# Eight row buffers, VectorE's normalisation at the end of its slot, and TensorE's down product between gate and up

## The chip, the core and the metric

The kernel runs on one NeuronCore of a Trainium2 chip. The metric is the time of one execution on the device in microseconds (us); the time of a kernel is the median of several runs. The engines are TensorE (PE in the rows; PEld is its weight load), VectorE (DVE), ScalarE (ACT), GpSimd (POOL) and SyncE (SP, which here only issues DMAs). Each has its own instruction queue and works through it in order; semaphores tie the queues together.

## The reference, cut to what matters

The input is 16 batches of 512 tokens with 128 features. The reference is one pre-norm transformer layer in float32:

```
x = x + attention(layernorm(x))      # one head of width 128, scores below the diagonal masked
x = x + moe(layernorm(x))
# moe, per token: sigmoid router over 4 groups, best group taken; its 2 experts weighted
#   gate = silu(x @ gate_w[e])       # 128 -> 256
#   up   = x @ up_w[e]               # 128 -> 256
#   out += w[e] * ((gate * up) @ down_w[e])   # 256 -> 128
```

Each token goes through the two experts of one of four groups, so the kernel sorts the 8192 tokens by group.

## The kernel before

**Two stages.** In the first 176 us attention runs batch by batch, and each finished token row (128 features, norm figures, two expert weights, token number: 136 floats) is scattered by GpSimd into a table in DRAM, sorted by group. The second stage, which the change is about, works through that table in 35 slots of 256 rows each (`SLOTS`). All rows of a slot belong to one group. The last pieces of attention (batches 14 and 15) are woven into the first slots by functions called `tail(s)`, which run on each engine right after its part of slot s. Slot tables for the last 18 slots are also made there, up to slot 12.

**One slot s, engine by engine.** Each engine runs its own `step2(s)`, for s from -1 on:

- SyncE: `load_rows(s)` (line 373) fetches the slot's 256 rows into `rowin[s % R2]`, one DMA of 136 KB. There are `R2 = 5` such buffers, and as many output buffers `outb`. From slot 5 on SyncE waits, before it issues the load, until the two output DMAs of slot s-5 have landed (`out_sent`, line 371). The queue is in order.
- VectorE: `hide(s,0)`, `lower_rows(s+1)`, `normalise(s+2)`, `finish(s-1)`, `hide(s,1)`. `normalise` (line 1164) waits for the rows of slot s+2 and writes `yn` in two instructions. `lower_rows` (line 1169) makes the low part `yl` of the transposed rows. `hide(s,h)` (line 1177) multiplies Silu(gate) of expert h by up, after TensorE's up product. `finish(s-1)` (two instructions `outx`, line 1182, two `outb`, line 1189) reads the down product of slot s-1 from PSUM.
- TensorE: gate and up of expert 0, `transpose_rows(s+1)` (line 1448, needs `yn` of s+1), `down(s-1)` (line 1479, 16 matmuls, needs both `hid` of s-1), gate and up of expert 1. A gate or an up product is six matmuls (lines 1456 to 1458, twice each): float32 is made from a rounded and a low part.
- ScalarE: Silu of each gate product (line 651) and `yh`, the rounded rows (line 645).
- GpSimd: `fetch_weights(s+3)` (line 507) gathers the slot's gate and up weights, 1 MB, into one of three buffers once the up products of slot s are done; where the group is the same as three slots earlier it moves nothing. Then `send(s)` (line 515): two indirect DMAs of `outb` to the output, after `finish(s)`. About 1.3 us of GpSimd's queue each.

**The join of the stages.** On TensorE `transpose_x2(n15)` (line 1323) follows slot 0, waits for `yl` of slot 1 (it overwrites the same PSUM bank), and `transpose_rows(2)` waits in turn until ScalarE has copied its result. `logits(n15)` (line 1337) follows slot 2 and waits for VectorE's `position_of_pick(n14)`. On VectorE `new_x(n15)` (line 784) precedes slot 0 and waits for the scatter of batch 12, whose row buffer it reuses.

Of the kernel before, what the change touches and what calls it, by code (L numbers as in the profile page):

```python
# [42 lines left out]
def preln_attention_moe_kernel(nc, x_d, w_d, macro_d, micro_d, gate_d, up_d, down_d, out_d):  # L43
# [19 lines left out]
    SLOTS = T // PAIR + G - 1  # L63
    ROWS = G * REGION + (G - 1) * PAIR
    R1 = 3
    R2 = 5
    R3 = 3


# [12 lines left out]
    with ctx:  # L82
        def sb(name, shape, dt=F32):
            return ctx.enter_context(nc.sbuf_tensor(name, shape, dt))

        def sem(name):
            return ctx.enter_context(nc.semaphore(name))
# [101 lines left out]

        rowin = [sb(f"rowin{r}", [P, 2, RW]) for r in range(R2)]  # L190
        yn = [sb(f"yn{r}", [P, 2, D]) for r in range(2)]
# [5 lines left out]
        outx = sb("outx", [P, 2, D])  # L197
        outb = [sb(f"outb{r}", [P, 2, D]) for r in range(R2)]

# [76 lines left out]

        rows_in = [sem(f"rows_in{r}") for r in range(R2)]
        yn_done = sem("yn_done")
        yT_ready = sem("yT_ready")
        yh_done = sem("yh_done")  # L280
        yl_done = sem("yl_done")
# [6 lines left out]
        out_done = sem("out_done")  # L288
        out_sent = [sem(f"out_sent{r}") for r in range(R2)]

# [18 lines left out]
        def live(k, late):  # L309
            return not isinstance(k.trip, int) or 0 <= k.off - late < B  # L310


        def expert_steps(eng, step, tail):
            for s in range(-1, TAIL_SLOTS):
                step(Turn(R2, 0, s))
                tail(s)
            for s in range(TAIL_SLOTS, SLOTS + 2):
                step(Turn(R2, 0, s))

        def slot_live(s, late):  # L320
            return 0 <= s.off - late < SLOTS
# [226 lines left out]
        def _(act):  # L548
# [21 lines left out]
            def copy_x2T(n):  # L570
                act.wait_ge(x2T_ready, n.count(1, 1))
                nc.scalar.activation(x2T[:, :], ps_tr[:, :], ACT.Copy).then_inc(x2T_done, 1)

            def exp_logits(n):
                act.wait_ge(log_scaled, n.count(1, 1))
                if n.has(1):
                    act.wait_ge(picked, (n - 1).count(PICK, 1))
                nc.scalar.activation(elog[:, :, :], slog[:, :, :], ACT.Exp, scale=-1.0).then_inc(exp_done, 1)
# [82 lines left out]
            def tail(s):  # L661
                if s == -1:
                    exp_logits(n14)
                    act.wait_ge(consts, N_CONST)

                    nc.scalar.activation(silu_first[:, :], ones[:, 0:1], ACT.Silu)
                if s == 0:
                    copy_x2T(n15)
                if s == 3:
                    exp_logits(n15)  # L670
# [5 lines left out]
        def _(dve):  # L676
# [481 lines left out]
            def normalise(n):  # L1158
                dve.wait_ge(rows_in[n.buf], n.round * 16 + 16)
                if n.has(2):  # L1160
                    dve.wait_ge(yT_ready, (n - 2).count(1, 1))
                rt = rowin[n.buf]
                for i in range(2):
                    nc.vector.tensor_scalar(yn[n.off % 2][:, i, :], rt[:, i, 0:D], rt[:, i, NEGMEAN:NEGMEAN + 1],  # L1164
                                            rt[:, i, RSTD:RSTD + 1], ALU.add, ALU.mult).then_inc(yn_done, 1)

            def lower_rows(n):
                dve.wait_ge(yh_done, n.count(1, 1))
                nc.vector.tensor_tensor(yl[n.off % 2][:, :], ps_y[:, 0:PAIR], yh[n.off % 2][:, :].bitcast(F32),
                                        ALU.subtract).then_inc(yl_done, 1)  # L1170

            def hide(s, h):
                dve.wait_ge(silu_done, s.count(2, h + 1))
                dve.wait_ge(u_ready, s.count(2, h + 1))
                if s.has(2):
                    dve.wait_ge(y_ready, (s - 2).count(2, 2))
                nc.vector.tensor_tensor(hid[s.off % 2][h][:, :], act_g[h][:, :], ps_u[h][:, :], ALU.mult).then_inc(h_done, 1)  # L1177
# [53 lines left out]
            def step2(s):  # L1231
                if slot_live(s, 0):
                    hide(s, 0)
                if slot_live(s, -1):
                    lower_rows(s + 1)
                if slot_live(s, -2):
                    normalise(s + 2)
                if slot_live(s, 1):
                    finish(s - 1)
                if slot_live(s, 0):  # L1240
                    hide(s, 1)

            expert_steps(dve, step2, tail)

        @block.tensor
        def _(pe):
# [67 lines left out]
            def transpose_x2(n):  # L1314
                pe.wait_ge(x1_step, n.count(X1, X1))
                if live(n, -3):
                    pe.wait_ge(xT_done, (n + 3).count(1, 1))
                else:
                    pe.wait_ge(x2T_done, n.count(1, 0))
                if n.off == B - 1:  # L1320
                    pe.wait_ge(yl_done, 2)
                for i in range(NT):
                    last = nc.tensor.transpose(ps_tr[:, i * P:(i + 1) * P], row[n.buf][:, i, 0:D], ident[:, :])
                last.then_inc(x2T_ready, 1)
# [44 lines left out]
            def attend(n):  # L1369
                pe.wait_ge(z_done, n.count(1, 1))  # L1370
                if live(n, -2):
                    pe.wait_ge(q_done, (n + 2).count(1, 1))
                else:
                    pe.wait_ge(x1_step, (n - 1).count(X1, X1))
                for i in range(NT):
                    last = nc.tensor.matmul(ps_o[:, i * D:(i + 1) * D], zT[:, i * P:(i + 1) * P],  # L1376
                                            wqkv[:, 2 * D:3 * D], start=True, stop=True)
                last.then_inc(o_ready, 1)
# [62 lines left out]
            def transpose_rows(n):  # L1441
                pe.wait_ge(yn_done, n.count(2, 2))
                if n.has(1):
                    pe.wait_ge(yl_done, n.count(1, 0))
                if n.off == 2:
                    pe.wait_ge(x2T_done, B)
                for i in range(2):
                    last = nc.tensor.transpose(ps_y[:, i * P:(i + 1) * P], yn[n.off % 2][:, i, :], ident[:, :])
                last.then_inc(yT_ready, 1)

            def product(s, h, v, out, done):
                w, hi, lo = wst[s.off % R3], yh[s.off % 2], yl[s.off % 2]
                for c in range(2):
                    at = v * EF + (2 * h + c) * P
                    o = out[:, c * PAIR:(c + 1) * PAIR]
                    nc.tensor.matmul(o, w[:, 0, at:at + P], hi[:, :], start=True, stop=False)  # L1456
                    nc.tensor.matmul(o, w[:, 1, at:at + P], hi[:, :], start=False, stop=False)  # L1457
                    last = nc.tensor.matmul(o, w[:, 0, at:at + P], lo[:, :], start=False, stop=True)  # L1458
                last.then_inc(done, 1)

            def gate_up(s, h):
                if s.has(1):
                    pe.wait_ge(silu_done, (s - 1).count(2, h + 1))
                product(s, h, 0, ps_g[h], g_ready)
                if s.has(1):
                    pe.wait_ge(h_done, (s - 1).count(2, h + 1))
                product(s, h, 1, ps_u[h], u_ready)
# [17 lines left out]
            def step2(s):  # L1485
                if slot_live(s, 0):
                    pe.wait_ge(yl_done, s.count(1, 1))
                    pe.wait_ge(w_fetched[s.off % R3], s.off // R3 * 16 + 16)
                    gate_up(s, 0)
                if slot_live(s, -1):  # L1490
                    transpose_rows(s + 1)
                if slot_live(s, 1):
                    down(s - 1)
                if slot_live(s, 0):
                    gate_up(s, 1)

            def tail(s):
                if s == -1:
                    logits(n14)
                    attend(n15)  # L1500
                    pe.wait_ge(s_masked, B * NT)
                if s == 0:
                    transpose_x2(n15)
                if s == 1:
                    positions(n14)
                if s == 2:
                    logits(n15)
                if s == 5:
                    positions(n15)
                if s == 7:  # L1510
                    count_all()
                if s == 12:
                    pe.wait_ge(table, TABLE)
                    nc.tensor.matmul(ps_index[:, FIRST:SLOTS], ones[:, :], wanted[:, FIRST:SLOTS], start=True,
                                     stop=True).then_inc(index_ready, 1)
# [28 lines left out]
```

## Time and profile before

| | us |
|---|---|
| median of 3 runs | 398.24 (398.18 to 401.17) |
| the profiled execution, its own time | 403.63 |
| its span, first to last instruction | 401.8 |
| attention, up to the first gate product | 175.9 |
| 35 slots, to the end of the last up product | 207.7 |
| last down product, finish and output | 18.2 |

Busy over the span: TensorE 350.3 us (87%), VectorE 276.7 (69%), ScalarE 188.6 (47%), GpSimd 251.0 (62%). The page's 40 slices show TensorE at 9 or more tenths through attention and at 7 to 9 through the slots. Matmuls are pipelined and their modelled ends overlap, so a slot is better read by the starts of its matmuls: a slot begins with its first line 1456. The profiled execution is 5.4 us longer than the median of the runs.

### The profile page before, as it was taken

What the parts mean: (1) busy time and instruction counts of PE and PEld (TensorE: products, weight loads), DVE (VectorE), ACT (ScalarE), POOL (GpSimd) and SP (SyncE); (2) the same over time, 40 slices, a digit from 0 to 9 for tenths busy, and PEclk for the clock granted to TensorE, in tenths of its full rate; (3) what the DMA queues carried; (4) which work ended last, traced back from release to release, by engine and by line L of the source; (5) the groups of instructions that cost most, each with busy time, mean ns of one, the idle gap of its engine ahead of it and who ended that gap; (6) DMA issues with size and microseconds to landing.
All of it is one profiled execution on the core that took longest, in us unless ns stands there. A gap on an engine that the chain in (4) does not pass through costs nothing.

```text
span 401.8 us, 8696 instructions
## 1 busy us (share of the span) xinstructions
PE 350.3 (87%) x2514; PEld 298.3 (74%) x2514; DVE 276.7 (69%) x1321; ACT 188.6 (47%) x481; POOL 251.0 (62%) x273
## 2 busy tenths in 40 slices
PE   5889999999999999777898989898979979998830
PEld 4567677677777777667898988887969879998830
DVE  3768998999999889848667676554545556646620
ACT  3688788788778876542252232222312232322200
POOL 5466788888888877772737776553636546566330
PEclk9999999999999999998899999998989999999995
DMA  8774652222222110480246463665627662562000
GB/s 203 231 258 167 201 184 82 81 82 82 81 86 76 56 55 30 129 326 14 56 174 230 165 232 120 235 209 157 233 62 249 240 230 78 180 220 56 25 16 0
DMA packets 43375, 56.18 MB, mean 140 GB/s; under 512 B 6328, under 2 KB 37689, under 8 KB 39745
## 3 DMA queue, kind: packets, MB, share of 16 engines
q0 software_dynamic: 9328, 33.84, 24.0%
q1 hardware_dynamic: 33184, 21.58, 17.8%
q8 instruction: 22, 0.36, 0.4%
q10 hardware_dynamic: 816, 0.20, 0.3%
q14 instruction: 25, 0.20, 0.1%
HBM read 53.31 MB, written 14.21 MB: 168 GB/s over the span
## 4 chain that ended last, share of the span: by engine, by line
PE 52%; DMA 13%; issue 10%; DVE 10%; POOL 6%; ACT 3%; SPq 2%; POOLq 0%; DVEq 0%; ACTq 0%
PE bank L1479 10%; PE bank L1309 6%; DMA rowin<-sorted_rows 6%; PE bank L1289 6%; DMA out_dram<-outb,rowin 4%; PE bank L1456 4%; PE bank L1457 4%; PE bank L1458 4%; PE bank L1301 3%; PE bank L1376 3%; POOL sorted_rows L445 3%; PE bank L1359 3%; PE bank L1337 2%; DVE hid L1177 2%; DMA sorted_rows<-row,place 2%
## 5 line engine op out<-in xcount | busy, mean ns | idle before, releaser
L515 POOL DMA_INDIRECT out_dram<-outb,rowin x70 | 69.5, 994 | 85.1 <-DVE outb L1189 66.9
L651 ACT ACTIVATE act_g<-bank 128x512 f32<-128x512 f32 x70 | 42.0, 599 | 129.5 <-PE bank L1458 129.5
L1479 PE MATMUL bank<-wd,hid 128*128 x560 | 75.2, 290 | 18.0 <-DVE hid L1177 14.7
L1479 PEld LDWEIGHTS bank<-wd,hid 128*128 128x128 f32 x560 | 69.1, 201 | 24.5 <-issue 24.5
L1456 PE MATMUL bank<-yh,wst 128*128 128x256 f32 x280 | 83.3, 298 | 0.2 <-issue 0.2
L1457 PE MATMUL bank<-yh,wst 128*128 128x256 f32 x280 | 79.6, 284 | 0.0
L1458 PE MATMUL bank<-yl,wst 128*128 128x256 f32 x280 | 79.5, 284 | 0.0
L445 POOL DMA_INDIRECT sorted_rows<-row,place x64 | 63.5, 992 | 17.8 <-issue 17.2
L1177 DVE TENSOR_TENSOR hid<-act_g,bank 128x512 f32<-128x512 f32 x70 | 47.4, 684 | 24.4 <-ACT act_g L651 12.2
L1456 PEld LDWEIGHTS bank<-yh,wst 128*128 128x128 f32 x280 | 54.0, 193 | 0.4 <-issue 0.4
L1457 PEld LDWEIGHTS bank<-yh,wst 128*128 128x128 f32 x280 | 53.9, 192 | 0.0
L1458 PEld LDWEIGHTS bank<-yl,wst 128*128 128x128 f32 x280 | 53.8, 192 | 0.0
L1164 DVE TENSOR_SCALAR yn<-rowin 128x128 f32<-128x128 f32 x70 | 21.3, 350 | 42.8 <-DMA rowin<-sorted_rows 42.7
L1309 PE MATMUL bank<-probsT,xn 128*128 128x512 f32 (+3 forms) x128 | 46.1, 442 | 0.4 <-ACT probsT L568 0.4
L1289 PE MATMUL bank<-xnT,qT 128*128 128x512 f32 (+3 forms) x128 | 45.3, 436 | 0.8 <-ACT qT L605 0.7
L507 POOL DMA_INDIRECT wst<-split_weights,wrow x35 | 36.6, 1045 | 10.6 <-issue 10.6
L568 ACT ACTIVATE probsT<-bank 128x512 f32<-128x512 f32 (+1 forms) x64 | 27.8, 436 | 20.2 <-PE bank L1301 19.0
L561 ACT ACTIVATE probs<-negs,negmax 128x512 f32<-128x512 f32 (+1 forms) x64 | 35.7, 558 | 1.5 <-DVE negmax L700 1.3
L692 DVE TENSOR_SCALAR zmask<-bank 128x512 f32<-128x512 f32 (+1 forms) x64 | 31.1, 486 | 3.7 <-PE bank L1291 2.7
L1182 DVE SCALAR_TENSOR_TENSOR outx<-bank,rowin 128x128 f32<-128x128 f32 x70 | 22.4, 346 | 13.5 <-PE bank L1479 13.5
L700 DVE CUSTOM_DVE_ANT_0 negs<-bank,zmask 128x512 f32<-128x512 f32 (+1 forms) x64 | 30.5, 477 | 0.1
L1301 PEld LDWEIGHTS bank<-ident,probs 128*128 128x128 f32 x160 | 19.2, 141 | 14.9 <-issue 9.8
(169 smaller groups left out, 657.6 us busy)
## 6 DMA issues: line engine op xcount, KB each, us to landing
rowin<-sorted_rows SPq DMA_DIRECT2D x35, 136.0 KB, 3.7
xin<-in_L_attn_x_dram SPq DMA_DIRECT2D x16, 256.0 KB, 2.9
xres<-in_L_attn_x_dram SPq DMA_DIRECT2D x16, 256.0 KB
split_weights<-wst SPq DMA_DIRECT2D x4, 1024.0 KB, 5.2
out_dram<-outb,rowin POOLq DMA_INDIRECT x70, 2.7
wgu<-in_L_ffn_gate_w_dram SPq DMA_DIRECT2D x4, 256.0 KB, 4.0
wgu<-in_L_ffn_up_w_dram SPq DMA_DIRECT2D x4, 256.0 KB, 4.3
wd<-in_L_ffn_down_w_dram SPq DMA_DIRECT2D x4, 256.0 KB, 5.0
```

Of the source, the lines that this page charges most:

```text
L445: nc.gpsimd.indirect_dma_start(out=scratch, out_offset=bass.IndirectOffsetOnAxis(ap=place[n.buf][:, i:i + 1], axis=0), in_=row[n.buf][:, i ...
L507: nc.gpsimd.indirect_dma_start(out=wst[s.off % R3][:, :, :].rearrange("p v f -> p (v f)").bitcast(F32), out_offset=None, in_=wsplit, in_of ...
L515: nc.gpsimd.indirect_dma_start(out=out_d.rearrange("b s d -> (b s) d"), out_offset=bass.IndirectOffsetOnAxis(ap=rowin[s.buf][:, i, TOKEN:T ...
L561: nc.scalar.activation(probs[n.buf][:, OFF[i]:OFF[i] + WIDTH[i]], negs[i % 2][:, 0:WIDTH[i]], ACT.Exp, bias=negmax[n.buf][:, i:i + 1], sca ...
L651: nc.scalar.activation(act_g[h][:, :], ps_g[h][:, :], ACT.Silu).then_inc(silu_done, 1)
L1177: nc.vector.tensor_tensor(hid[s.off % 2][h][:, :], act_g[h][:, :], ps_u[h][:, :], ALU.mult).then_inc(h_done, 1)
L1289: nc.tensor.matmul(ps_s[i % 2][:, 0:WIDTH[i]], qT[n.buf][:, i * P:(i + 1) * P], xnT[n.buf][:, i * P:S], start=True, stop=False)
L1309: mm = nc.tensor.matmul(ps_z[:, 0:(j + 1) * P], xn[n.buf][:, j, :], probsT[m][:, 0:(j + 1) * P], start=m == 0, stop=m == NT - 1)
L1456: nc.tensor.matmul(o, w[:, 0, at:at + P], hi[:, :], start=True, stop=False)
L1457: nc.tensor.matmul(o, w[:, 1, at:at + P], hi[:, :], start=False, stop=False)
L1458: last = nc.tensor.matmul(o, w[:, 0, at:at + P], lo[:, :], start=False, stop=True)
L1479: last = nc.tensor.matmul(ps_out[i][:, e * D:(e + 1) * D], hid[n.off % 2][e][:, (c % 2) * PAIR + i * P:(c % 2) * PAIR + (i + 1) * P], wd[: ...
```

## The change

Four edits, all in the second stage:

1. `R2` goes from 5 to 8: eight row buffers and eight output buffers, so the load of slot s waits for the output of slot s-8.
2. On VectorE `normalise(s+2)` moves from the middle of the slot to its end, behind `finish(s-1)` and `hide(s,1)`.
3. On TensorE `gate_up` is split in `gate` and `up`, and the second expert's gate product comes ahead of `down(s-1)`, its up product behind it.
4. `transpose_x2(n15)` on TensorE and `copy_x2T(n15)` on ScalarE go one slot later, with their two waits.

```diff
-    R2 = 5
+    R2 = 8
@@ ScalarE, tail
-                if s == 0:
+                if s == 1:
                     copy_x2T(n15)
@@ VectorE, step2
                     hide(s, 0)
                 if slot_live(s, -1):
                     lower_rows(s + 1)
-                if slot_live(s, -2):
-                    normalise(s + 2)
                 if slot_live(s, 1):
                     finish(s - 1)
                 if slot_live(s, 0):
                     hide(s, 1)
+                if slot_live(s, -2):
+                    normalise(s + 2)
@@ TensorE, transpose_x2 and transpose_rows
                 if n.off == B - 1:
-                    pe.wait_ge(yl_done, 2)
+                    pe.wait_ge(yl_done, 3)
...
-                if n.off == 2:
+                if n.off == 3:
                     pe.wait_ge(x2T_done, B)
@@ TensorE, products
-            def gate_up(s, h):
+            def gate(s, h):
                 if s.has(1):
                     pe.wait_ge(silu_done, (s - 1).count(2, h + 1))
                 product(s, h, 0, ps_g[h], g_ready)
+
+            def up(s, h):
                 if s.has(1):
                     pe.wait_ge(h_done, (s - 1).count(2, h + 1))
                 product(s, h, 1, ps_u[h], u_ready)
@@ TensorE, step2
-                    gate_up(s, 0)
+                    gate(s, 0)
+                    up(s, 0)
                 if slot_live(s, -1):
                     transpose_rows(s + 1)
+                if slot_live(s, 0):
+                    gate(s, 1)
                 if slot_live(s, 1):
                     down(s - 1)
                 if slot_live(s, 0):
-                    gate_up(s, 1)
+                    up(s, 1)
@@ TensorE, tail
-                if s == 0:
+                if s == 1:
                     transpose_x2(n15)
-                if s == 1:
                     positions(n14)
```

## Rows read from the trace of the kernel before

**Rows 1.** Timeline of PE: start us, us, operation; first matmul of slots 4 and 34.

```profile
204.41 0.28 PE L1456 MATMUL bank<-yh,wst 128*128 128x256 f32 x1
...
378.40 0.28 PE L1456 MATMUL bank<-yh,wst 128*128 128x256 f32 x1
```

**Rows 2.** Timeline of PE, slot 27 and the start of slot 28.

```profile
340.21 0.28 PE L1456 MATMUL bank<-yh,wst 128*128 128x256 f32 x1
...
341.63 0.38 PE L1448 MATMUL bank<-ident,yn 128*128 128x128 f32 x2
341.94 2.05 PE L1479 MATMUL bank<-wd,hid 128*128 x16
343.74 0.37 PE L1456 MATMUL bank<-yh,wst 128*128 128x256 f32 x1
...
344.53 0.28 PE L1456 MATMUL bank<-yh,wst 128*128 128x256 f32 x1
...
345.23 0.28 PE L1456 MATMUL bank<-yh,wst 128*128 128x256 f32 x1
```

**Rows 3.** Waits after 190 us: us in total, times, longest.

```profile
DVE yn L1164 <- DMA rowin<-sorted_rows: 42.7, 22, 4.5
...
PE bank L1479 <- DVE hid L1177: 14.7, 11, 2.0
```

**Rows 4.** Timeline of all engines, slot 19; in brackets idle time before, and its releaser.

```profile
293.47 0.60 DVE L1164 TENSOR_SCALAR yn<-rowin 128x128 f32<-128x128 f32 x2 [4.46 <-DMA rowin<-sorted_rows]
...
294.12 0.44 PE L1448 MATMUL bank<-ident,yn 128*128 128x128 f32 x2 [0.72 <-DVE yn L1164]
...
294.50 0.60 DVE L1189 SCALAR_TENSOR_TENSOR outb<-bank,rowin,outx 128x128 f32<-128x128 f32 x2
...
295.02 1.27 DVE L1177 TENSOR_TENSOR hid<-act_g,bank 128x512 f32<-128x512 f32 x2
...
296.58 3.49 PE L1479 MATMUL bank<-wd,hid 128*128 x16 [2.02 <-DVE hid L1177]
```

**Rows 5.** Windows: length, busy PE PEld DVE ACT POOL, PE clock share, DMA.

```profile
293.00:303.00 10.00, 7.26 (x47) 6.83 (x46) 5.59 (x16) 1.91 (x4) 4.04 (x4) 0.83 0.33 117
```

**Rows 6.** Waits of SyncE's queue after 150 us.

```profile
SPq L372 <- DMA out_dram<-outb,rowin: 159.7, 29, 25.2
```

**Rows 7.** DMA issues after 164 us; the last number is the median us to landing.

```profile
rowin<-sorted_rows SPq DMA_DIRECT2D x35, 136.0 KB, 3.7
out_dram<-outb,rowin POOLq DMA_INDIRECT x70, 2.7
wst<-split_weights,wrow POOLq DMA_INDIRECT x35, 5.7
```

**Rows 8.** Timeline of DVE, slot 27.

```profile
342.82 0.60 DVE L1164 TENSOR_SCALAR yn<-rowin 128x128 f32<-128x128 f32 x2
...
344.02 0.35 DVE L1182 SCALAR_TENSOR_TENSOR outx<-bank,rowin 128x128 f32<-128x128 f32 x1 [0.34 <-PE bank L1479]
344.29 0.60 DVE L1189 SCALAR_TENSOR_TENSOR outb<-bank,rowin,outx 128x128 f32<-128x128 f32 x2
345.49 0.69 DVE L1177 TENSOR_TENSOR hid<-act_g,bank 128x512 f32<-128x512 f32 x1 [0.60 <-ACT act_g L651]
```

**Rows 9.** Timeline of POOL, the sends of slot 26 and the next weight fetch.

```profile
345.68 1.01 POOL L515 DMA_INDIRECT out_dram<-outb,rowin  x1 [1.35 <-DVE outb L1189]
...
348.29 1.05 POOL L507 DMA_INDIRECT wst<-split_weights,wrow  x1 [0.30 <-issue]
```

**Rows 10.** Waits from 163 to 206 us, where the stages join.

```profile
DVE row L784 <- DMA sorted_rows<-row,place: 4.2, 1, 4.2
...
PE bank L1323 <- DVE yl L1169: 4.0, 1, 4.0
...
PE bank L1337 <- DVE posm L680: 1.7, 1, 1.7
```

**Rows 11.** DMA from 170 to 182 us.

```profile
DMA packets 1409, 3.67 MB, mean 306 GB/s; under 512 B 208, under 2 KB 959, under 8 KB 1071
```

## Prediction

> **What bounds the kernel now.** Attention is not touched, so I read only what follows 176 us. First the timeline of TensorE: between the first matmuls of slots 4 and 34 lie 173.99 us [rows 1], 30 slots of 5.80 us each. Then one slot in which TensorE never pauses, slot 27 [rows 2]: 340.21 to 345.23, 5.02 us. It is made of gate and up of expert 0 (1.42 us to the transposes), two transposes (0.31), down (1.80), gate (0.79, its first matmul slow to start behind another kind) and up (0.70). So the 30 slots hold 30 x 5.02 = 150.6 us of TensorE's work and 23.4 us of something else, and the kernel is bound by TensorE only in its best slots.
>
> The table of waits says what the rest is [rows 3]: VectorE waits 42.7 us in 22 places for the rows that `normalise` reads, and TensorE 14.7 us for `hid`. The timeline of slot 19 joins the two [rows 4]: `normalise` starts at 293.47 after 4.46 us without rows; in VectorE's queue `finish` and `hide(18,1)` stand behind it; TensorE has done its transposes and waits for `hid` until 296.58. It is paid twice: the sixteen down matmuls then take 3.49 us against 2.05 in slot 27 [rows 2, 4], and the granted clock over these 10 us is 0.83 [rows 5], so TensorE spent part of them at 1.2 instead of 2.4 GHz.
>
> Why are the rows late? SyncE's queue waits 159.7 us in 29 places for output DMAs [rows 6]: no load starts before the output five slots earlier has landed. From slot 27: the sends of slot 26 start at 345.68 and, half-way to the fetch at 348.29, at about 347.0 [rows 9]. The second lands 2.7 us later and a load takes 3.7 [rows 7]: 353.4, or 13.2 us after the start of slot 27 (340.21). These rows, of slot 31, are read in slot 29, two slots on, at the place that `normalise` has in slot 27, 342.82 [rows 8], 2.6 us into the slot: 10.0 + 2.6 = 12.6 us. The load is late by half a microsecond even in the median.
>
> **The change part by part.** My sum is made against the profiled execution's own 403.63 us, which is 5.39 above the median of the runs, 398.24.
>
> *Eight buffers.* The load of slot s now waits for slot s-8. By the same steps rows arrive 13.2 us after a slot start and are wanted five slots later, at over 25 us. The lead is some 12 us, more than any of the waits (4.5 at most, [rows 3]). I take all 23.4 us of excess as gone: -23.4, and put back below what has other causes. Bound from the other side: the row wait is at least the 14.7 us that TensorE was seen to wait for `hid` in this stretch [rows 3].
>
> *Price at the start.* SyncE issues eight loads before slot 0 instead of five: 3 x 136 KB = 0.42 MB more, while DMA moves 306 GB/s [rows 11]: 1.4 us. VectorE waits there 4.2 us for the scatter of batch 12, and TensorE behind it 4.0 us for `yl` [rows 10], so a delay of that scatter is a delay of slot 1. Bounds 0 (the loads are served after the scatter) and 1.4; I take 1.4, since the traffic of all queues ends in the same window. The Trainium skill (DMA: Bandwidth & Descriptors, Queues, rings and completion order) says that each DMA engine takes turns between its queues packet by packet; by that the extra loads do take their share out of the weight fetches and scatters, which is the 1.4; served in order of issue they would cost 0.
>
> *Normalise last.* This is where I expect a new wait. Take N as the start of the next slot. `hide(s,1)` can start when up is done: 345.49 with N = 345.23, so N+0.26 [rows 2, 8]. It is also behind `finish`. In slot 27 the second `outx` starts 0.28 after TensorE left down (344.02 against 343.74, [rows 2, 8]), the `outb` follow 0.27 later [rows 8], `hid` 0.52 after them (294.50 to 295.02, [rows 4]): 1.07 after down. In the new order only up (0.79 behind down) follows, so that is N+0.28: both agree. One `hid` occupies 0.60 of the queue (half of 1.27 for two, less the overlap, [rows 4]), so `normalise` starts at N+0.88, ends its two instructions 0.60 later and releases the transposes 0.05 after that (293.47 to 294.12 is 0.65, [rows 4]): N+1.53. TensorE would like to start them at N+1.42. So 0.11 us, and some 0.05 more, since the pair of transposes takes 0.44 after a wait against 0.38 without one [rows 2, 4]: 0.15 per slot, 30 x 0.15 = +4.5. Bounds: 0 (if any step is a tenth shorter) and 0.35 (one more such hand-over of 0.2), so 0 to 10.5.
>
> *Gate before down.* `down(s-1)` waits for `hide(s-1,1)`, done at N+0.28+0.69 = N+0.97. In slot 27 down starts at N+1.73 [rows 2], in the new order at about N+2.5: the cover grows from 0.76 to 1.5 us. TensorE's work is the same 24 + 2 + 16 matmuls; one slow start after a change of kind more, at down to up, and one less between down and gate: 0. What is later is `finish`, by the 0.70 of the product that now stands ahead of down instead of behind it; who waits for it are `send` and, behind it in GpSimd's queue, the weight fetch. Before, the fetch for slot s+3 goes out 3.06 us after the start of slot s+1 (348.29 against 345.23, [rows 2, 9]) and lands 5.7 later [rows 7], at 8.8 of the 10.0 us to its use. After, at 3.76 + 5.7 = 9.5 of 10.3: hidden, with 0.8 us to spare in place of 1.2.
>
> *Transposes of batch 15 one slot later.* The wait of 4.0 us in front of them [rows 10] is really for VectorE, stuck behind the scatter; gate of slot 1 needs `yl` of slot 1 just as well and will wait in their place: 0. `logits(n15)` waits for `position_of_pick(n14)`, which on VectorE now comes after a `normalise` of 0.6 us more: the 1.7 of [rows 10] becomes 2.3, +0.6.
>
> *What stays.* Not all excess of the 30 slots is rows; the smaller pieces of attention in slots 4 to 12 have waits of their own. I leave 0.8 us (bounds 0 and 23.4 - 14.7 = 8.7, [rows 3]); nearer the low end, since 22 of the slots show a row wait.
>
> Sum: 403.63 - 23.4 + 1.4 + 4.5 + 0.6 + 0.8 = 387.5. What of the 5.39 us between profile and median comes along? If it is rows late in that one execution, it is gone in both: 387.5 is then also the median. If it lies elsewhere, the median is 382.1. I take the middle: **385 us**.
>
> **The rivals.**
>
> *A. As summed*, 382 to 388 by the offset alone, 379 to 391 with the bounds of the transposes' wait. For it: the new lead of 12 us. Against: five small durations decide 0.15 us.
>
> *B. The weights become the bound.* Fetch latency L and the 3.76 us from slot start to issue (3.06 + 0.70) must fit in two slots: a slot is at least (3.76 + L)/2. At the median 5.7 that is 4.7, no bound; at L = 7, which denser DMA could bring, 5.4 us: 30 x 0.38 = 11.4 in place of 4.5, so 392.
>
> *C. The load still comes late* for reasons of DMA, and the change only does half of what it says: 12 us more than A, 397, which is no change. Against it: the median landing of 3.7 us [rows 7] is far below the lead.
>
> *D. Slower: TensorE waits for `normalise` in every slot.* VectorE's chain `finish`, `hide`, `normalise` is now in series with the transposes. Place: line 1448; price: 30 times the wait. It decides from (23.4 - 2.8)/30 = 0.69 us per slot; at 0.9 the profiled sum is 410, the median about 407. For it: the chain has no slack by my own reckoning. Against: I would have to be wrong by four times the wait, and a TensorE that waits also moves N, so that the wait doesn't feed on itself.
>
> *E. No wait at all* at the transposes: 4.5 less, 380.
>
> **How the numbers follow.** About 1% (4 us) is what a measurement of this kernel can tell from no change. Chances: A 0.58, B 0.14, C 0.08, D 0.08, E 0.12. The predicted time is A's, 385. The range: 378 (E with its offset) to 394 (B with its offset) leaves out C and D and little else. Faster by over 1%: A, E, B, 0.84; within 1%: most of C, 0.08; slower: D, 0.08.
>
> **What would show it.** Right: SyncE's wait on `out_sent` no longer followed by a wait of `yn` for rows (42.7 us down to a few); 30 slots of about 5.2 us; a clock near full through the slots; small waits of about 0.1 to 0.2 us at line 1448 for `yn` in most slots; TensorE's wait for `hid` at line 1479 gone; the wait in front of slot 1 longer by about 1.4 us. Wrong: waits at line 1456 for the weight fetch (B); waits at line 1164 for rows (C); waits of over 0.5 us at line 1448 (D).

## Result and profile after

The changed kernel takes 385.27 us (median; 382.71 to 386.94), the kernel before 399.71 us (398.18 to 401.64): a ratio of 0.963, 95% interval 0.958 to 0.968. The forecast was 385. The profiled execution of the changed kernel took 383.86 us itself, 1.4 under its median, with a span of 382.0.

The page of the changed kernel (busy time of TensorE, its granted clock in 40 slices, and two of its costliest groups):

```profile
span 382.0 us, 8695 instructions
...
PE 346.1 (91%) x2514; PEld 297.1 (78%) x2514; DVE 279.5 (73%) x1321; ACT 188.3 (49%) x481; POOL 250.7 (66%) x273
...
PEclk9999999999999999998969999999999999999995
...
L1456 PE MATMUL bank<-yh,wst 128*128 128x256 f32 x280 | 86.5, 309 | 5.0 <-issue 3.7
...
L1481 PE MATMUL bank<-wd,hid 128*128 x560 | 69.3, 277 | 1.7 <-DVE hid L1177 1.7
```

Its waits after 190 us (us in total, times, longest):

```profile
POOL out_dram L515 <- DVE outb L1189: 43.9, 25, 6.3
...
PE bank L1456 <- issue: 3.7, 3, 1.8
PEld bank L1448 <- DVE yn L1164: 2.6, 13, 0.6
...
PE bank L1337 <- DVE posm L680: 2.2, 1, 2.2
...
PE bank L1481 <- DVE hid L1177: 1.7, 1, 1.7
```

And the waits of SyncE's queue after 150 us:

```profile
SPq L372 <- DMA out_dram<-outb,rowin: 114.0, 23, 18.9
...
SPq L372 <- DMA sorted_rows<-padrow: 8.3, 1, 8.3
```

Against [rows 3]: the row in which `normalise` waits for rows (42.7 us in 22 places) is no longer there at all, and TensorE's wait for `hid` has gone from 14.7 us in eleven places to one of 1.7. SyncE still waits for outputs, 114.0 against 159.7 us [rows 6], but nobody waits for SyncE. What TensorE waits for now is `issue` at line 1456 in three places (the weights, below), which is new, and the logits at line 1337, 2.2 us where it was 1.7 [rows 10].

Three stretches of the changed kernel (start:end, length, busy time of PE, PEld, DVE, ACT, POOL, granted clock, DMA share, GB/s): slots 0 to 3, slots 4 to 33, and the piece around the logits:

```profile
176.50:203.40 26.90, 23.36 (x171) 22.97 (x171) 15.91 (x62) 9.69 (x17) 12.91 (x13) 0.85 0.35 118
203.40:358.70 155.30, 151.16 (x1269) 146.71 (x1268) 107.08 (x310) 48.70 (x92) 97.00 (x96) 1.00 0.57 189
186.00:204.00 18.00, 15.79 (x114) 15.60 (x113) 10.57 (x44) 5.04 (x8) 8.21 (x8) 0.81 0.28 94
```

By the first matmuls of slots 4 and 34 the 30 slots take 155.36 us in place of 173.99 [rows 1]: 18.6 of the 19.8 us by which the two profiled executions differ. Another 1.0 lies ahead of slot 4 (it begins at 203.40, not 204.41) and 0.2 behind slot 33. Of these 30 slots, 25 now take 4.92 to 5.10 us. The longer ones are slot 9 (5.19), slot 5 (5.65) and slots 12, 13 and 16 (5.66, 6.90, 6.60).

One slot of the changed kernel, 27, on TensorE (start, us, operation), with the start of slot 28:

```profile
323.64 0.28 PE L1456 MATMUL bank<-yh,wst 128*128 128x256 f32 x1
...
325.16 0.44 PE L1448 MATMUL bank<-ident,yn 128*128 128x128 f32 x2
325.35 0.36 PE L1456 MATMUL bank<-yh,wst 128*128 128x256 f32 x1
...
326.14 1.95 PE L1481 MATMUL bank<-wd,hid 128*128 x16
327.85 0.36 PE L1456 MATMUL bank<-yh,wst 128*128 128x256 f32 x1
...
328.64 0.28 PE L1456 MATMUL bank<-yh,wst 128*128 128x256 f32 x1
```

and VectorE around the start of that slot:

```profile
323.91 0.68 DVE L1177 TENSOR_TENSOR hid<-act_g,bank 128x512 f32<-128x512 f32 x1
324.51 0.60 DVE L1164 TENSOR_SCALAR yn<-rowin 128x128 f32<-128x128 f32 x2
```

With N = 323.64: `hid` at N+0.27, `normalise` at N+0.87, transposes at N+1.52. The prediction had N+0.28, N+0.88 and N+1.53. Behind the transposes the matmuls of gate follow after 0.19 us, where down followed after 0.31 [rows 2].

### The profile page after: what moved, and what is told of

Read it like the earlier page. It is cut to its first block and busy times, and to the rows that moved or that the text cites. A ratio compares the mean times of both kernels' runs of the same rounds, so it can differ in the third digit from the quotient of the medians.

```text
span 382.0 us, 8695 instructions
## 1 busy us (share of the span) xinstructions
PE 346.1 (91%) x2514; PEld 297.1 (78%) x2514; DVE 279.5 (73%) x1321; ACT 188.3 (49%) x481; POOL 250.7 (66%) x273
## 3 DMA queue, kind: packets, MB, share of 16 engines
q1 hardware_dynamic: 33184, 21.58, 18.6%
## 5 line engine op out<-in xcount | busy, mean ns | idle before, releaser
L1456 PE MATMUL bank<-yh,wst 128*128 128x256 f32 x280 | 86.5, 309 | 5.0 <-issue 3.7
L1457 PE MATMUL bank<-yh,wst 128*128 128x256 f32 x280 | 79.6, 284 | 0.0
L1481 PE MATMUL bank<-wd,hid 128*128 x560 | 69.3, 277 | 1.7 <-DVE hid L1177 1.7
L1481 PEld LDWEIGHTS bank<-wd,hid 128*128 128x128 f32 x560 | 66.0, 193 | 2.1 <-issue 1.9
L1182 DVE SCALAR_TENSOR_TENSOR outx<-bank,rowin 128x128 f32<-128x128 f32 x70 | 24.4, 350 | 43.0 <-PE bank L1481 43.0
L568 ACT ACTIVATE probsT<-bank 128x512 f32<-128x512 f32 (+1 forms) x64 | 27.8, 436 | 19.9 <-PE bank L1301 18.6
L1301 PE MATMUL bank<-ident,probs 128*128 128x128 f32 x160 | 28.5, 277 | 0.5 <-ACT probs L561 0.5
```

The costliest lines, as they stand in the source:

```text
L1301: last = nc.tensor.transpose(ps_pt[m % 2][:, i * P:(i + 1) * P], probs[n.buf][:, at:at + P], ident[:, :])
L1481: last = nc.tensor.matmul(ps_out[i][:, e * D:(e + 1) * D], hid[n.off % 2][e][:, (c % 2) * PAIR + i * P:(c % 2) * PAIR + (i + 1) * P], wd[: ...
```

## Experiments

All in one table: the median, the ratio to the kernel before on the same chip with its 95% interval, and from each profiled execution the start of slot 4 and the time of slots 4 to 33 (from the first matmuls of slots 4 and 34). The medians come from several sessions, in which the kernel before had 399.71 to 401.93; so the ratios are what is compared. The profiled execution of e8 took 384.59 us, 6.7 above its median, and has no entry in the last two columns. The fourth edit (batch 15 one slot later) has no run of its own: it is in e4 and e6 to e10, and not in e1, e2, e3, e5 and e11.

| kernel | median us | ratio | slot 4 starts | slots 4 to 33 |
|---|---|---|---|---|
| before | 399.71 | 1 | 204.41 | 173.99 |
| changed | 385.27 | 0.963 [0.958, 0.968] | 203.40 | 155.36 |
| e1: eight buffers alone | 385.2 | 0.962 [0.954, 0.970] | 203.00 | 154.58 |
| e2: `normalise` last alone | 402.32 | 1.004 [1.000, 1.008] | 204.31 | 172.46 |
| e3: gate, down, up alone | 397.91 | 0.996 [0.991, 1.001] | 202.59 | 170.11 |
| e4: all but the buffers | 390.83 | 0.979 [0.969, 0.988] | 205.25 | 156.18 |
| e5: e2, group read ahead | 388.15 | 0.966 [0.957, 0.976] | 204.24 | 158.73 |
| e6: changed, four weight buffers | 380.91 | 0.948 [0.939, 0.958] | 202.96 | 151.77 |
| e7: changed, position early | 380.47 | 0.949 [0.941, 0.956] | 198.95 | 155.15 |
| e8: e6 and e7 | 377.93 | 0.940 [0.933, 0.948] | | |
| e10: e8 once more | 379.44 | 0.944 [0.940, 0.949] | 198.94 | 155.55 |
| e9: e8, table early | 376.57 | 0.938 [0.933, 0.943] | 199.21 | 151.27 |
| e11: e9 without move and split | 379.08 | 0.945 [0.940, 0.950] | 200.12 | 152.55 |

### Each part of the change alone

**e1**, the kernel before with one line changed:

```diff
-    R2 = 5
+    R2 = 8
```

> The kernel before with eight buffers and nothing else. Theory of the prediction (buffers carry the gain, the three other edits are worth nothing or cost a little): rows no longer late, slots of about 5.0 us after slot 4, so the time of the changed kernel, 385 us, or a few us less since the transposes never wait for the normalisation. Rival (the gate product ahead of down is needed as cover for the wait for hid): waits at the down product stay, some 0.1 to 0.3 us a slot, 388 to 394 us.

Measured: 385.2 us, the changed kernel's own time. The row of `yn` and `rowin` is missing from its waits (176 to 402 us), and two of the rows that are left are

```profile
PEld bank L1479 <- issue: 7.2, 25, 1.8
...
PE bank L1479 <- DVE hid L1177: 1.6, 1, 1.6
```

Slots 4 to 33 take 154.58 us, most of them 5.02 to 5.07. So the three more buffers carry the whole gain; the other three edits add nothing to it that these runs can measure.

**e2**, the kernel before with the move alone (five buffers, gate and up together):

```diff
-                if slot_live(s, -2):
-                    normalise(s + 2)
                 if slot_live(s, 1):
                     finish(s - 1)
                 if slot_live(s, 0):
                     hide(s, 1)
+                if slot_live(s, -2):
+                    normalise(s + 2)
```

> The kernel before, five buffers, only the normalisation moved to the end of VectorE's slot. Theory of the prediction: the gain is that of the buffers, so rows stay late and the time stays at 398 us or above. Rival (the move alone gives the rows time enough): rows arrive 13.2 us after a slot start and are now wanted at 10.0 + 5.9 = 15.9 instead of 12.6, 2.7 us to spare, so most of the 42.7 us of row waits goes: 386 to 391 us.

Measured: 402.32 us, no gain. Yet the row waits are gone here too, since rows are wanted some 3 us later: 0.87 us into the next slot, not 2.6 into this one [rows 8]. What came in their place is another row at the down matmuls (waits after 190 us):

```profile
PEld bank L1479 <- issue: 23.1, 33, 1.8
...
PE bank L1479 <- issue: 12.6, 29, 0.6
...
PEld bank L1448 <- DVE yn L1164: 4.5, 24, 0.2
```

Every one of the 30 slots takes 5.68 to 5.94 us. One place in TensorE's timeline shows it:

```profile
326.74 0.44 PE L1448 MATMUL bank<-ident,yn 128*128 128x128 f32 x2
327.60 0.82 PE L1479 MATMUL bank<-wd,hid 128*128 x5 [0.43 <-issue]
```

Transposes to down take 0.86 us; in slot 27 of the kernel before they take 0.31 [rows 2]. What stands between them in the code is `group_of` in `down`, which reads the number of the expert group from a table into a register of TensorE's queue. That instruction, of the same place (times in ns, then first and last start):

```profile
L1439 PEldq TENSOR_LOAD <-slot_group x1: 308/308/308, 326.8 to 326.8; - x1
```

It starts after the transposes were released and not before, takes 0.31 us, and register operations follow. In the kernel before the transposes don't wait in a good slot. In slot 27 the same read starts there 0.4 us ahead of the transposes (341.63, [rows 2]), and costs nothing:

```profile
L1439 PEldq TENSOR_LOAD <-slot_group x1: 299/299/299, 341.2 to 341.2; - x1
```

In e2 it stands behind a wait of every slot: 0.55 us for the read and some 0.15 for the wait itself make the 0.7.

**e3**, the kernel before with gate and up split and down between them alone:

```diff
... (gate_up split in two, as in the change)
-                    gate_up(s, 0)
+                    gate(s, 0)
+                    up(s, 0)
                 if slot_live(s, -1):
                     transpose_rows(s + 1)
+                if slot_live(s, 0):
+                    gate(s, 1)
                 if slot_live(s, 1):
                     down(s - 1)
                 if slot_live(s, 0):
-                    gate_up(s, 1)
+                    up(s, 1)
```

> The kernel before, five buffers, normalisation in the middle, only the second gate product ahead of down. Theory of the prediction: the cover of down grows by 0.7 us, but finish and so the output and the next row load come 0.7 us later, and VectorE is blocked by the rows as before: 398 to 403 us, same or slower. Rival (cover is what matters): TensorE's 14.7 us of waits for hid shrink by up to 0.8 us in each of 22 places: 388 to 392 us.

Measured: 397.91 us; the interval of the ratio just takes in 1. The waits (176 to 402 us) are those of the kernel before, the rows' even longer:

```profile
DVE yn L1164 <- DMA rowin<-sorted_rows: 57.9, 25, 4.6
...
PE bank L1481 <- DVE hid L1177: 12.5, 14, 1.7
```

The cover for `hid` does little while the rows are late.

**e4**, the changed kernel with five buffers:

```diff
-    R2 = 8
+    R2 = 5
```

> The changed kernel with five buffers again. Theory of the prediction: the gain is gone, 397 to 401 us. Rival (the move alone gives the rows time enough): they arrive at 13.9 us and are wanted at 15.9, so nearly all of the gain stays, 385 to 389 us, with row waits of a few us in all.

Measured: 390.83 us. Without any new buffer that is more than half of the gain (a ratio of 0.979 against 0.963, with an interval from 0.969 to 0.988). In the profiled execution, which with 386.50 is the fastest of the four, the row wait is down to

```profile
DVE yn L1164 <- DMA rowin<-sorted_rows: 3.5, 4, 1.4
```

So the buffers are sufficient, but most of the gain can be had without them: the move, if the split goes with it, gives the rows most of the time that they lacked. What the other executions (389.80 to 393.45) wait for is not shown.

### Why the move alone gains nothing

**e5**: e2 with the read of the group ahead of the transposes.

```diff
... (down takes g instead of reading it)
+                if slot_live(s, 1):
+                    g = group_of(s - 1)
                 if slot_live(s, -1):
                     transpose_rows(s + 1)
                 if slot_live(s, 1):
-                    down(s - 1)
+                    down(s - 1, g)
```

> e2_norm_last_only (five buffers, normalisation last) with one line more: the group number that down needs is read into TensorE's register ahead of the transposes instead of behind them. Theory (the 5.72 us slots of e2 come from TensorE's queue: the read stands behind the transposes' wait for the normalisation and takes 0.86 us to the first down matmul): slots of about 5.1 us, 386 to 391 us. Rival (the slots are longer because the down product waits for hid or the rows are late after all): no change, 400 to 403 us.

Measured: 388.15 us in place of e2's 402.32. Most slots are 5.06 us; the two longest, 11 and 16 (6.25 and 10.08), have the two row waits that are left (waits, 176 to 402 us):

```profile
PEld bank L1448 <- DVE yn L1164: 8.6, 21, 3.6
...
DVE yn L1164 <- DMA rowin<-sorted_rows: 4.9, 2, 3.4
```

The transposes wait as before, and the slot no longer pays for the read. That it was the read, and not the wait for `normalise`, is thereby shown. In the changed kernel the same read (the same view) stands at

```profile
L1439 PEldq TENSOR_LOAD <-slot_group x1: 301/301/301, 325.3 to 325.3; - x1
```

behind the transposes at 325.16 too, but there the six matmuls of gate run from 325.35 on while it is done, and down follows them without a gap. This is what the split is worth: it hides what the move lays bare.

### What the changed kernel still waits for

**e6**: the changed kernel with four weight buffers; the fourth fetch is issued behind the scatter of batch 13.

```diff
-    R3 = 3
+    R3 = 4
...
-            for s in range(R3):
+            for s in range(3):
                 fetch_weights(Turn(R2, 0, s))
             scatter(n12)
...
             scatter(n13)
+            fetch_weights(Turn(R2, 0, 3))
```

> The changed kernel with a fourth weight buffer; the fourth fetch goes out before slot 0, every later one a slot earlier than now. Theory (the long slots 12, 13 and 16, 4.2 us over 5.0 in all, wait for weight fetches that GpSimd issues late and that land late beside the row loads and padding): these slots fall to about 5.0 us, 380 to 382 us. Rival (DMA itself is short in that stretch, so the wait only moves): 384 to 386 us.

Measured: 380.91 us, a ratio of 0.948 against 0.963. Slots 12, 13 and 16 take 5.07, 4.96 and 5.00 us in place of 5.66, 6.90 and 6.60, and slots 4 to 33 take 3.6 us less. In the changed kernel TensorE's timeline has at the starts of slots 13, 14 and 17

```profile
250.12 0.35 PE L1456 MATMUL bank<-yh,wst 128*128 128x256 f32 x1 [0.45 <-issue]
...
257.02 0.35 PE L1456 MATMUL bank<-yh,wst 128*128 128x256 f32 x1 [1.82 <-issue]
...
273.54 0.36 PE L1456 MATMUL bank<-yh,wst 128*128 128x256 f32 x1 [1.44 <-issue]
```

and GpSimd's timeline the fetches for the first two (slots 13 and 14), with the one before:

```profile
238.90 1.05 POOL L507 DMA_INDIRECT wst<-split_weights,wrow  x1 [0.30 <-issue]
...
244.15 1.05 POOL L507 DMA_INDIRECT wst<-split_weights,wrow  x1 [0.31 <-issue]
...
248.52 1.05 POOL L507 DMA_INDIRECT wst<-split_weights,wrow  x1 [0.30 <-issue]
```

The fetch of 244.15 landed at 250.03 and the one of 248.52 at 256.93, each 0.1 us ahead of the matmul that waited. The first is late in its issue: with a scatter of attention in each slot GpSimd issues four transfers in 5.25 us (238.90 to 244.15), which is more than a slot of 5.00, so it falls behind. The second took 8.4 us to land, not 5.7 [rows 7]. DMA of the changed kernel from 248 to 262 us (the last number is the median us to landing):

```profile
DMA packets 1819, 3.52 MB, mean 251 GB/s; under 512 B 352, under 2 KB 1413, under 8 KB 1509
...
sorted_rows<-padrow SPq DMA_DIRECT2D x4, 136.0 KB, 5.6
...
wst<-split_weights,wrow POOLq DMA_INDIRECT x3, 8.2
```

The four padding writes go out from 247.68 on, beside the fetch for slot 14. That they are what makes it slow fits the time and wasn't tried by itself. The third fetch, for slot 17, is not beside them: it is issued on time (265.70, 3.76 us into slot 15) and lands 7.75 us later (273.45), when the padding has landed (260.02) and the row loads queued behind it go out. Nor does the fourth buffer make the fetches faster. Those of e6 from 247 to 280 us (line 507) have

```profile
DMA to landing us min/median/max: 7.8/8.4/8.9
```

and from 176 to 376 us e6 moves 40.7 MB where the changed kernel moves 33.1, which fits that fewer slots find the weights of their group in the buffer when it is four slots old. What the buffer gives is the lead that hides such a landing.

**e7**: the changed kernel with VectorE's `position_of_pick(n14)`, for which the logits of batch 15 wait, moved to the start of its slot.

```diff
                 if part == 1:
-                    position_of_pick(n)
+                    if n.off != B - 2:
+                        position_of_pick(n)
...
                 if s == 1:
+                    position_of_pick(n14)
                     stats2(n15)
```

> The changed kernel; on VectorE position_of_pick(n14) goes from behind slot 2 to the end of slot 1, so that logits(n15) on TensorE need not wait for it. Theory (the 2.2 us wait in front of line 1337 is what lets the granted clock fall, and slots 2 and 3 pay 6.2 us over 5.0 each for both): 5 to 6 us less than the changed kernel, 379 to 381 us. Rival (the clock falls at this place anyway): the wait alone, 2 us less, 383 us.

Measured: 380.47 us, a ratio of 0.949 against 0.963, or 4.8 us by the medians, for a wait of 2.2 (by the profiled executions slot 4 begins 4.45 earlier). The same window as above, of this kernel:

```profile
186.00:204.00 18.00, 18.00 (x161) 17.83 (x160) 13.57 (x54) 7.96 (x14) 11.22 (x11) 1.00 0.31 101
```

The granted clock is 1.00, where the changed kernel has 0.81; slots 2 and 3 take 5.73 and 4.93 us in place of 8.77 and 7.47. Of these 5.6 us the wait is 2.2; the other 3.4 fit the matmuls behind it, which in the changed kernel run at the lower of the two levels (a clock of 0.50) for a while:

```profile
194.75:201.50 6.75, 6.75 (x33) 6.75 (x33) 1.36 (x4) 1.88 (x4) 2.90 (x3) 0.50 0.58 205
```

The second part is not the same in every execution. With the same wait of 2.2 us, e6 has over the window of 18 us

```profile
186.00:204.00 18.00, 15.79 (x127) 15.61 (x127) 11.91 (x48) 5.09 (x9) 8.24 (x8) 0.91 0.51 180
```

**e8**: both, four weight buffers and the early position.

> e6_four_weights and e7_position_early together on the changed kernel. If the two places are independent the gains add: 4 + 5.5 us less than the changed kernel, 374 to 378 us. If the weights are the next bound once the slots are closer, less than the sum, 378 to 381 us.

Measured: 377.93 us. The two may add up only in part: by the ratios the sum would be 0.934, and 0.940 was measured, but the intervals leave that open. A second run of the same kernel looks for the rest:

> e8_both once more, for an undisturbed profile: the median of e8_both, 378 us; slots 2 and 3 and slots 12, 13 and 16 near 5.0 us.

Measured: 379.44 us. Every slot from 6 on takes 4.92 to 5.36 us but slot 16, which takes 8.67; of that, TensorE's timeline has

```profile
263.97 0.44 PE L1451 MATMUL bank<-ident,yn 128*128 128x128 f32 x2 [2.00 <-DVE yn L1166]
```

and the waits (176 to 402 us)

```profile
DVE yn L1166 <- DMA rowin<-sorted_rows: 1.7, 1, 1.7
```

It is the first load behind the padding: SyncE's queue waits 10.6 us for the padding's last write before it. The same slot is long in other profiled executions in which this load is late: 11.62 us in e8, 10.08 in e5, 8.94 in the kernel before.

**e9**: e8 with the table of padded rows two slots earlier, so that the padding goes out earlier.

```diff
                 if s == 8:
                     last_ends()
-                if s == 9:
                     last_tiles()
-                if s == 10:
+                if s == 9:
                     last_past()
-                if s == 11:
                     last_slots()
-                if s == 12:
+                if s == 10:
```

(and the same 12 to 10 on TensorE)

> e8_both with the second slot table made two slots earlier (VectorE's four parts in slots 8 and 9, TensorE's and VectorE's use of it in slot 10), so that SyncE's padding and the first row load behind it go out earlier. Theory (slot 17's rows hang on four padding writes that land 9 to 12 us after their issue beside the weight fetches, and in some executions that is too late): no execution pays for it, 376 to 378 us with a narrow spread. Rival (VectorE's longer slots 8 and 9 cost what it brings): 378 to 380 us.

Measured: 376.57 us, the lowest median of all: 0.938 of the kernel before, with an interval that overlaps those of e8 and e10. Its page and the stretch in which the others had their long slots:

```profile
span 373.6 us, 8695 instructions
...
PE 342.6 (92%) x2514; PEld 293.7 (79%) x2514; DVE 279.8 (75%) x1321; ACT 188.3 (50%) x481; POOL 251.1 (67%) x273
```

```profile
255.00:285.00 30.00, 30.00 (x254) 29.07 (x253) 20.60 (x55) 9.47 (x18) 18.30 (x18) 1.00 0.79 269
```

TensorE is busy for 30.00 of 30.00 us at a granted clock of 1.00. The 30 slots take 151.27 us; three are over 5.1 (slots 5, 21 and 29: 5.64, 5.17, 5.16).

**e11**: e9 with `normalise` back in its old place and gate and up together again, that is the kernel before with the buffers of rows and weights, early position and early table only. The fourth edit is out of it too.

> e9_table_early without two of the change's edits: normalisation in the middle of VectorE's slot and down ahead of the second gate product, as before. Theory (with eight buffers these two edits are worth nothing): within 2 us of e9_table_early. Rival (they bring cover that counts once the other waits are gone): 3 to 5 us more.

Measured: 379.08 us, 2.5 more than e9, though the intervals of the ratios touch. Most of its slots take 5.02 to 5.08 us in place of 4.96 to 5.03, and its waits (176 to 402 us) have a row that in e9 is a single place of 1.8 us:

```profile
PEld bank L1480 <- issue: 8.3, 29, 1.8
```

That is the first weight load of down, some 0.2 us late in 28 slots. Where nothing else is left to wait for, e9 is 1.3 us shorter than e11 in slots 4 to 33, by one profiled execution of each; this fits the move and the split, but is not clear of noise.

## Why the prediction was right, and where it was right by chance

The mechanism held; the median of 385 is partly the sum of errors that cancel. The terms, against the profiled executions (403.63 before, 383.86 after; the sum said 387.5, so 3.6 too much):

- **Eight buffers, -23.4.** Right: e1 has the whole gain, the row wait is gone, SyncE's wait stays and hurts nobody. The Trainium skill (Perfetto Trace Analysis, Optimization Strategy) says that a gap which comes back over a stretch on the engine that should be busy can mean too few buffers; the trace agrees: TensorE's wait for `hid` was 14.7 us in eleven places and is 1.7 in one. The step from landing to need also explains e2 and e4, in which rows are wanted later in the slot. Its sizes were too small: in the kernel before VectorE was ready for the rows of slot 31, the ones that I followed, 12.8 us after the start of slot 27 and had them after 14.2, not 13.2. The lead was 1.4 us short there, not half a microsecond (the line below). What I did not draw from it is that the move gives this lead too, and that the parts are therefore not to be added up.

```profile
354.40 0.60 DVE L1164 TENSOR_SCALAR yn<-rowin 128x128 f32<-128x128 f32 x2 [1.43 <-DMA rowin<-sorted_rows]
```

- **Three more loads at the start, +1.4.** Wrong: 0. VectorE's wait for the scatter of batch 12 ended at 179.54 in the changed kernel, at 181.04 in the one before, and in e1 to e7 between 180.28 and 181.40, with five loads and with eight. The Trainium skill (DMA: Bandwidth & Descriptors, Queues, rings and completion order) says that DMA engines take turns between queues; no run here shows a price of that at this place, and whether turns were taken the rows don't tell. TensorE's wait for `yl` was 1.3 us instead of the 5.4 that I expected; in the other runs it was 0.6 to 2.7 with eight loads and 0.7 to 4.0 with five. Together with the next term slot 4 begins 3.0 us ahead of my sum.
- **Batch 15 one slot later, +0.6.** The wait itself came out: 2.21 us for the 2.3 said [rows 10]. But I had counted the wait alone, though [rows 5] show a lower clock behind a wait for rows. Slots 2 and 3 together take 16.24 us in place of 14.13: 2.1 more, of which 0.5 is the wait and the rest fits the clock of 0.81. In the profiled executions of e4, e5 and e6, with the same wait, they take 0.5 to 0.6 more than in the kernel before, so 0.6 was right where the clock stayed higher (0.84 to 0.91).
- **Transposes wait for `normalise`, +4.5.** The times were right to 0.01 us (N+1.52), the price was not: 0. TensorE does lose 0.1 us in front of the transposes, but gate follows them 0.12 us sooner than down did. I had put the two kinds of edge into two parts and valued the second at 0.
- **Gate before down, 0.** The size held; the working was incomplete, and this is the step where the prediction's account failed. I looked for its worth in the cover for `hid`, and named the matmuls but not the register read in front of down. When a wait is added, what stands behind it in the same queue has to be listed, and on TensorE I listed only matmuls. e2 shows the price without the split, 0.7 us a slot. In size that is rival D at its break-even point of 0.69, and e2 comes out where that point says: 402.32 against 401.25. The place is another: D has TensorE wait at line 1448, and in e2 that wait is 4.5 us in 24 places, while the time is lost in front of line 1479. With the split it is gone, as e4 with its slots of 5.0 us shows.
- **Weight fetch hidden, with 0.8 us to spare.** Wrong in three of 30 slots: 4.2 us over 5.00 in slots 12, 13 and 16, which e6 takes away. My margin was made from a median landing of 5.7 us and an issue 3.76 us into the slot; where attention's scatters fill GpSimd's queue the issue came 4.7 us into the slot (239.46 to 244.15), and where the padding is written the landing took 8.4. Behind the padding one took 7.75. So rival B was true in three slots, and had been priced as all or nothing (its 0.38 us a slot should have been 0.36 against the 5.02 used elsewhere, which changes nothing).
- **What stays, +0.8.** Slot 5 alone has 0.65; about right. There the transposes wait 0.4 us for `yn`, and five small matmuls of batch 15 follow.
- **Half of the offset of 5.39 us.** Wrong: the changed kernel's median is 1.4 above its profiled execution, not 2.7 below the sum. The -3.6 of the sum and the +4.1 here cancel.

The sum was thus 3.0 too high at the start, 4.5 too high at the transposes and 4.2 too low at the weights. The range of 378 to 394 took all of it in.

Of the signs given: clock near full (1.00), no wait of `yn` for rows, `hid` gone but for one place: as said. Waits for `yn` at line 1448 are there (2.6 us in 13 places), but not in most slots. Slots of 5.2 us and a longer wait in front of slot 1: not as said.

Open: why slots 0 and 1 are longer than the others was not looked into, nor what share the padding has in the slow fetches, nor what makes the lower clock last longer in one execution than in another.

## What to carry to other kernels

Compare when a transfer lands with when it is wanted, both counted from the same slot: rows that came some 1.4 us late in the slot followed, and late in 22 places, cost about 4% here, and a buffer, or a later reader, mends it; the two are then not to be added. When an edit puts a wait into a queue, list everything that is queued behind it, register reads for a dynamic address too, and put work that needs none of them in between. And price a fetch by its slowest neighbourhood (the queue that issues it, the transfers beside it), not by the median of its landings; one more buffer for it brought about as much as the wait in three slots cost.

## What the runs showed of the hardware

- A wait of TensorE of 2.21 us was followed by a stretch (194.75 to 201.50 us) at a granted clock of 0.50, that is, at 1.2 GHz; without the wait it is 1.00 (e7). Slots 2 and 3 are 5.6 us shorter then. With the same wait e6 has 0.91 over 186 to 204 us, where the changed kernel has 0.81.
- A read of a number into a register of TensorE's queue (0.30 us) did not pass a wait in front of it (e2): 0.86 us from the transposes to the first matmul that needs the number, 0.31 us where there was no wait.
- The landing of a weight fetch went from 5.7 us in the median to 8.4 beside four writes of 136 KB, at 251 GB/s over that window; in e6, which moves more weights, it was 7.8 to 8.9 from 247 to 280 us; three loads of 136 KB more at the start, where 306 GB/s were moved [rows 11], delayed nothing that could be seen.
